# One program from the first instruction: a decoder layer's attention phase whose weight split and first batch share one block

### What is the reference?

```python
def _layernorm(x, axis=-1, eps=1e-05): ...

def _L0_attn_ref(x, Wq, Wk, Wv, Wo):       # x is (32, 128, 1024) float32, 32 heads of 32, 8 key heads
    q = (x @ Wq.T).reshape(b, t, H, DH).transpose(0, 2, 1, 3)
    k = (x @ Wk.T).reshape(b, t, HKV, DH).transpose(0, 2, 1, 3)
    v = (x @ Wv.T).reshape(b, t, HKV, DH).transpose(0, 2, 1, 3)
    q = q * cos + _rotate_half(q) * sin
    k = k * cos + _rotate_half(k) * sin
    scores = einsum(q, k) / sqrt(DH), causal mask, softmax
    ctx = jnp.einsum('bhgtk,bhkd->bhgtd', attn, v)
    out = ctx.reshape(b, H, t, DH).transpose(0, 2, 1, 3).reshape(b, t, E)
    return out @ Wo.T

x = x + _L0_attn_ref(_layernorm(x), Wq, Wk, Wv, Wo)
x = x + _L0_xattn_ref(_layernorm(x), ctx_4096, ctx_4096, ...)   # second phase
x = x + _L0_ffn_ref(_layernorm(x), ...)                         # second phase
```

### What was edited?

The two blocks of the attention phase become one. The sync engine issues the load of batch 0 first, then the small weights, the wqkv chunks, batch 0's context, the tables and the wo chunks. VectorE normalises batch 0 around the maxima of the wqkv chunks. The largest value of a matrix is spread over the partitions by a TensorE transpose and a VectorE maximum instead of GpSimd's all-reduce. The weights are loaded into the tensors that will hold their halves, two chunks behind, so that the split of chunk k waits for the low part of chunk k-2. TensorE multiplies batch 0 by each wqkv chunk as soon as its low part is there, into three banks at once, and turn 0 has no projection of its own. The maxima of wo come from ScalarE in turn 0 (a bound: the sum of absolute values of each row of a chunk); wo is split in turn 1, interleaved with its softmax work, on ScalarE (output_high) and VectorE (output_low). From turn 2 on nothing differs.

```diff
+        wqkv = sb("wqkv", [P, KC + 2, 2 * NQKV], FP16)
+        wo = sb("wo", [P, KC + 2, 2 * E], FP16)
+        wqkv_hi, wqkv_lo = wqkv[:, 0:KC, 0:NQKV], wqkv[:, 0:KC, NQKV:2 * NQKV]
+        wo_hi, wo_lo = wo[:, 0:KC, 0:E], wo[:, 0:KC, E:2 * E]
+        in_qkv = [wqkv[:, k + 2, :].bitcast(FP32) for k in range(KC)]
+        in_o = [wo[:, k + 2, :].bitcast(FP32) for k in range(KC)]
...
+        staging = prob[:, :, :, :].rearrange("p k g t -> p (k g t)")
+        swq, swk = staging[:, 0:XO], staging[:, XO:2 * XO]
+        swv = staging[:, 2 * XO:3 * XO].rearrange("p (q c) -> p q c", c=P)
+        swo = staging[:, 3 * XO:4 * XO].rearrange("p (q c) -> p q c", c=P)
+        chunk_max = sb("chunk_max", [P, 2, KC])
+        spill = probt[:, :, :].rearrange("p k t -> p (k t)").bitcast(FP16).rearrange("p (k t) -> p k t", t=E)
...
-        def walk(eng, run, weights=None):
-
-            run(-1, True, False, False, False, False)
-            if weights:
-                weights()
+        def walk(eng, run, begin, after=None):
+
+            begin()
             run(0, True, True, False, False, False)
+            if after:
+                after()
             run(1, True, True, True, False, False)
             run(2, True, True, True, True, False)
...
+            def begin():
+                load_x(0)
+                for dst, src in ((id32[:, :], d["ident"]), (swq, d["xwq_t"]), (swk, d["xwk_t"]),
+                                 (swv, d["xwv"].rearrange("(q p) c -> p q c", p=P)),
+                                 (swo, d["xwo_t"].rearrange("(q p) o -> p q o", p=P))):
+                    sp.dma_start(dst, src).then_inc(s_xw, 16)
+                for k in range(KC):
+                    sp.dma_start(in_qkv[k], d["wqkv_t"][k * P:(k + 1) * P, :]).then_inc(s_w[k], 16)
+                load_ctx(0)
+                for dst, src in ((mask_sb, "mask"), (cos_in, "cos"), (sin_in, "sin_signed")):
+                    sp.dma_start(dst[:, :], d[src]).then_inc(s_tab, 16)
+                for k in range(KC):
+                    sp.dma_start(in_o[k], d["wo_t"][k * P:(k + 1) * P, :]).then_inc(s_wo_in, 16)
+                for dst, src in (("bo", "bo"), ("gain", "g")):
+                    sp.dma_start(shared[dst][:, :], d[src]).then_inc(s_vec, 16)
...
+                if isinstance(i, int) and i == 0:
+                    output_bound(0)
+                    output_bound(1)
...
+                if isinstance(i, int) and i == 0:
+                    output_bound(4)
+                    output_bound(5)
+                    output_bound(6)
+                    output_bound(7)
...
                     xnt_high(i + 1, 1)
-
-            def weights():
+                if isinstance(i, int) and i == 1:
+                    output_high(7)
+
+            def begin():
+                act.wait_ge(s_xpow, 1)
+                nc.scalar.activation(shared["wq_hi"][:, :], swq, ACT.Identity, scale=small[:, 6:7]).then_inc(s_xwhi, 1)
+                nc.scalar.activation(shared["wk_hi"][:, :], swk, ACT.Identity, scale=small[:, 7:8]).then_inc(s_xwhi, 1)
+                xnt_high(0, 0)
+                xnt_high(0, 1)
+                act.wait_ge(s_pow, 1)
                 for k in range(KC):
-                    nc.scalar.activation(wo_hi[:, k, :], stage_o[k], ACT.Identity, scale=wup[:, 1:2]).then_inc(s_wohi, 1)
-
-            walk(act, run, weights)
+                    if k > 1:
+                        act.wait_ge(s_wlo, k - 1)
+                    nc.scalar.activation(wqkv_hi[:, k, :], in_qkv[k], ACT.Identity, scale=wup[:, 0:1]).then_inc(s_whi, 1)
+
+            def output_bound(k):
+                act.wait_ge(s_wo_in, 16 * KC)
+                nc.scalar.activation(spill[:, k, :], in_o[k], ACT.Abs, accum_out=chunk_max[:, 1, k:k + 1]).then_inc(s_osum, 1)
+
+            def output_high(k):
+                if k == 0:
+                    act.wait_ge(s_pow, 2)
+                if k > 1:
+                    act.wait_ge(s_wolo, k - 1)
+                nc.scalar.activation(wo_hi[:, k, :], in_o[k], ACT.Identity, scale=wup[:, 1:2]).then_inc(s_wohi, 1)
+
+            walk(act, run, begin)
...
                 if soft:
                     masked_max(c, 0)
                     masked_max(c, 1)
+                if isinstance(i, int) and i == 1:
+                    output_power()
+                if soft:
                     masked_max(c, 2)
                     masked_max(c, 3)
...
                     masked_max(c, 6)
+                if isinstance(i, int) and i == 1:
+                    output_low(0)
...
+                if isinstance(i, int) and i == 1:
+                    output_low(5)
+                if isinstance(i, int) and i == 0:
+                    after()
+                    output_max()
                 if ln:
                     ctx_max(i + 1)
                     xnt_low(i + 1, 0)
+                if isinstance(i, int) and i == 1:
+                    output_low(6)
                 if back:
...
+            def begin():
+                ln_statistics(0)
+                ln_moments(0)
+                dve.wait_ge(s_xw, 80)
+                nc.vector.tensor_reduce(small[:, 0:1], swq, AX.X, ALU.max, apply_absolute_value=True).then_inc(s_xmax, 1)
+                nc.vector.tensor_reduce(small[:, 1:2], swk, AX.X, ALU.max, apply_absolute_value=True).then_inc(s_xmax, 1)
+                ln_scale(0)
+                ln_rows(0)
+                dve.wait_ge(s_xspread, 1)
+                then_next(nc.vector.tensor_reduce(small[:, 2:4], acc[2][:, 0:2 * P].rearrange("p (n t) -> p n t", t=P), AX.X, ALU.max))
+                then_next(nc.vector.tensor_scalar(small[:, 4:6].bitcast(I32), small[:, 2:4].bitcast(I32), 0x7F800000, None,
+                                                  ALU.bitwise_and))
+                then_next(nc.vector.tensor_scalar(small[:, 4:6], small[:, 4:6], P_LEAST, None, ALU.max))
+                then_next(nc.vector.reciprocal(small[:, 6:8], small[:, 4:6]))
+                nc.vector.tensor_scalar(small[:, 6:8], small[:, 6:8], W_UP, None, ALU.mult).then_inc(s_xpow, 1)
+                dve.wait_ge(s_xpow, 1)
+                nc.vector.tensor_scalar(shared["scale_q"][:, :], small[:, 4:5], 1.0 / (LN_UP * W_UP), None, ALU.mult)
+                nc.vector.tensor_scalar(shared["scale_k"][:, :], small[:, 5:6], 1.0 / W_UP, None, ALU.mult)
                 for k in range(KC):
-                    dve.wait_ge(s_wohi, k + 1)
-                    nc.vector.scalar_tensor_tensor(wo_lo[:, k, :], stage_o[k], wup[:, 1:2], wo_hi[:, k, :],
-                                                   ALU.mult, ALU.subtract).then_inc(s_wolo, 1)
-
-            walk(dve, run, weights)
+                    dve.wait_ge(s_w[k], 16)
+                    nc.vector.tensor_reduce(chunk_max[:, 0, k:k + 1], in_qkv[k], AX.X, ALU.max,
+                                            apply_absolute_value=True).then_inc(s_chunk, 1)
+                    if k == 0:
+                        dve.wait_ge(s_u, 1)
+                        for half in range(2):
+                            nc.vector.tensor_copy(shared["u"][:, half:XH:2, :],
+                                                  scores[:, 2 + half, :].rearrange("p (q c) -> p q c", c=P)).then_inc(s_utaken, 1)
+                        nc.vector.tensor_copy(shared["id16"][:, :], id32[:, :])
+                        nc.vector.tensor_copy(shared["idh"][:, :], id32[:, :])
+                    if k == 2:
+                        xnt_low(0, 0)
+                        xnt_low(0, 1)
+                    if k == 3:
+                        dve.wait_ge(s_xwhi, 2)
+                        then_next(nc.vector.scalar_tensor_tensor(shared["wq_lo"][:, :], swq, small[:, 6:7], shared["wq_hi"][:, :],
+                                                                 ALU.mult, ALU.subtract))
+                    if k == 4:
+                        then_next(nc.vector.scalar_tensor_tensor(shared["wk_lo"][:, :], swk, small[:, 7:8], shared["wk_hi"][:, :],
+                                                                 ALU.mult, ALU.subtract))
+                dve.wait_ge(s_chunk, KC)
+                nc.vector.tensor_reduce(wmax[:, 0:1], chunk_max[:, 0, :], AX.X, ALU.max).then_inc(s_wmax, 1)
+                dve.wait_ge(s_tab, 48)
+                for src, up in ((cos_in, cos_up), (sin_in, sin_up)):
+                    nc.vector.tensor_scalar(up[:, :], src[:, :], QK_UP / (LN_UP * W_UP), None, ALU.mult)
+                dve.wait_ge(s_wspread, 1)
+                power(0)
+                ctx_max(0)
+                for k in range(KC):
+                    dve.wait_ge(s_whi, k + 1)
+                    nc.vector.scalar_tensor_tensor(wqkv_lo[:, k, :], in_qkv[k], wup[:, 0:1], wqkv_hi[:, k, :],
+                                                   ALU.mult, ALU.subtract).then_inc(s_wlo, 1)
+                nc.vector.tensor_scalar(scale_s[:, 0:1], wpow[:, 0:1], DH ** -0.5 / QK_UP ** 2, wpow[:, 0:1],
+                                        ALU.mult, ALU.mult)
```

(130 more changed lines are left out.)

160 lines of the change are left out of this document (14 added, 146 removed).

### What does the profiler show before the change?

How to read it: one execution, slowest core, us unless ns; L and a number is a source line. 1 busy time by engine, 2 the same in 40 slices (tenths; PEclk the granted TensorE clock), 3 DMA queues, 4 the chain that set the end, 5 groups by cost and what they waited for, 6 DMA issues and landing times.

```text
span 2704.1 us, 52216 instructions
## 1 busy us (share of the span) xinstructions
PE 2543.1 (94%) x15856; PEld 1440.3 (53%) x15856; DVE 2109.8 (78%) x4261; ACT 1709.3 (63%) x4247; POOL 1159.9 (43%) x907
## 2 busy tenths in 40 slices
PE   0899999999999999986899999999999999999995
PEld 0455555555555555542455556555555555555552
DVE  6877777777777777762688888888888888888884
ACT  2655666665556666652676776767667676776763
POOL 0334444444444444441235444453544445344452
PEclk9999999999999999997999999999999999999997
DMA  4222222222222222221411111111111111111110
GB/s 189 63 87 78 85 82 81 93 93 93 93 84 79 90 74 91 93 71 55 175 48 47 47 55 54 47 47 47 47 50 59 47 47 47 47 47 56 53 40 16
DMA packets 54254, 188.78 MB, mean 70 GB/s; under 512 B 6336, under 2 KB 7616, under 8 KB 54208
## 3 DMA queue, kind: packets, MB, share of 16 engines
q1 hardware_dynamic: 54208, 188.21, 20.1%
HBM read 121.05 MB, written 67.14 MB: 70 GB/s over the span
## 4 chain that ended last, share of the span: by engine, by line
PE 48%; ACT 2%; issue 1%; DVE 1%; POOL 1%; DMA 0%; POOLq 0%; SPq 0%; DVEq 0%; ACTq 0%
PE bk L1849 8%; PE ba L1811 8%; PE bt L1801 4%; PE bt L1790 4%; PE bk L1767 2%; PE bu L1832 2%; PE bk L1769 2%; PE bk L1768 2%; PE bk L1856 2%; PE bq L1753 2%; PE bq L1754 2%; PE bq L1755 2%; PE ba L1832 2%; ACT codet L1329 1%; PE ba L1838 1%
## 5 line engine op out<-in xcount | busy, mean ns | idle before, releaser
L1226 POOL TENSOR_TENSOR qe<-qe,qinv 128x512 f32<-128x512 f32 x256 | 282.9, 1110 | 693.1 <-DVE qinv L1490 693.1
L514 ACT ACTIVATE prob<-prob,negmax 128x128 f32<-128x128 f32 x1024 | 396.1, 390 | 230.6 <-DVE negmax L635 230.4
L462 POOL TENSOR_TENSOR prob<-prob,rsum 128x512 f32<-128x512 f32 x256 | 318.1, 1262 | 501.9 <-DVE rsum L639 501.9
L1300 ACT COPY kext<-bt 128x512 f32<-128x512 f32 x256 | 149.4, 583 | 250.8 <-PE ba L1811 137.5
L522 ACT COPY probt<-scores 128x512 f32<-128x512 f32 x256 | 147.5, 591 | 184.7 <-PE scores L929 184.6
L1811 PE MATMUL ba<-kext,cxt 128*128 128x512 f32 x512 | 251.6, 593 | 1.6 <-ACT kext L1300 1.6
L1496 DVE TENSOR_REDUCE kneg<-bk 128x1 f32<-128x1024 f32 x128 | 156.7, 1224 | 104.3 <-PE bk L1769 103.9
L1849 PE MATMUL bk<-qet,gm 128*128 128x512 f32 x512 | 230.4, 593 | 2.1 <-issue 1.4
L1305 ACT ACTIVATE qe<-qe,x_scale_q 128x512 f32<-128x512 f32 x256 | 186.3, 728 | 42.7 <-DVE qe L1479 42.7
L1486 DVE TENSOR_REDUCE qsum<-qe 128x8 f32<-128x512 f32 x256 | 173.9, 679 | 41.6 <-ACT qe L1305 41.6
L857 PE MATMUL acc<-wqkv_hi,xnt_hi 128*128 128x512 f16 x512 | 195.7, 382 | 1.2 <-DVE xnt_lo L698 1.2
(11 more groups left out here) (209 smaller groups left out, 6345.0 us busy)
## 6 DMA issues: line engine op xcount, KB each, us to landing
cx_dram<-cx_out SPq DMA_DIRECT2D x32, 513.0 KB, 6.5
cx_all<-cx_dram SPq DMA_DIRECT2D x32, 513.0 KB, 3.5
xa<-x SPq DMA_DIRECT2D x32, 512.0 KB, 3.9
cx_in<-ctx SPq DMA_DIRECT2D x32, 512.0 KB, 4.5
xres<-x SPq DMA_DIRECT2D x32, 512.0 KB, 4.6
x_dram<-x SPq DMA_DIRECT2D x32, 512.0 KB, 2.9
xn_dram<-xn_all SPq DMA_DIRECT2D x32, 512.0 KB, 2.9
x_xn<-xn_dram SPq DMA_DIRECT2D x32, 512.0 KB, 4.5
```

The costliest lines, as they stand in the source:

```text
L462: nc.gpsimd.tensor_tensor(prob[:, k], prob[:, k], rsum[:, k].unsqueeze(2).to_broadcast([P, NG, P]), ALU.mult).then_inc(s_norm, 1)
L514: last = nc.scalar.activation(prob[:, k, g, :], prob[:, k, g, :], ACT.Exp, bias=negmax[:, k, g:g + 1], accum_out=psums[:, k, g:g + 1])
L1226: nc.gpsimd.tensor_tensor(e, e, qinv[:, r, :].unsqueeze(2).to_broadcast([P, XH, XD]), ALU.mult).then_inc(S["q_norm"], 1)
```

### How long did it take before?

| | |
|---|---|
| time before, median of 3 | 2706.96 us (2705.89 to 2708.79) |
| profiled execution, its own time | 2705.9 us |
| its span | 2704.1 us |
| busy share of the span: PE, DVE, ACT, POOL | 94%, 78%, 63%, 43% |
| instructions | 52216 |
| mean DMA rate | 70 GB/s |

### What was predicted before the run?

The prediction took the attention phase's uncovered start chain, set mostly by VectorE, as the bound. It summed 38.5 - 12.5 - 11 = 15 us gained, allowed 1 more for waits, and forecast 2693 us, range 2683 to 2704.

### Faster or slower?

Faster: a run takes 0.53% less time than it did.

The changed kernel took 2691.16 us (median of 5, 2688.69 to 2693.25) against 2705.89 us of the kernel before (median of 5); the ratio is 0.9947, with a 95% interval of 0.9935 to 0.9958. Its profiled execution took 2688.69 us with a span of 2686.9 us. The instructions went from 52216 to 52223, so hardly any work was removed; it was moved.

A forecast was written before the change was run, and what follows sets the result against it.

The forecast's parts named there:

- The first low part: Start of wqkv's split on VectorE: near 35 us instead of 37.37, with about 5.5 us of batch 0's work ahead.
- The earlier end of batch 0's projection: Start of the attention phase: batch 0 projected near 55 us instead of 93.54, 38.5 us earlier.
- The projection: Batch 0 on TensorE: needs 18.1 us as before, more than the eight low parts do.
- What turn 0 gives back: Turn 0: first masked score 18 us after the projection instead of 5.5, as work loses its cover; 12.5 us lost.
- What turn 1 gives back: Turn 1: wo's low parts, 9.7 us, and 1.3 for the power on nearly full VectorE lengthen it by 11 us.
- 1 for waits: Allowance of 1 us more for waits between the interleaved halves of wo.
- The way to 2714 us: Strongest opposing case: TensorE idling in batch 0's projection, 9 us more, and VectorE and ScalarE waiting 12 us in turn 1.
- the sum: Start-up and turns 0 and 1: 38.5 - 12.5 - 11 = 15 us gained, with 1 us more allowed for waits.

### Why was the prediction right?

**The main cause.** Batch 0's projection ends 40.6 us sooner (at 52.9 instead of 93.5 us), and 24.6 us of that are given back in turns 0 and 1, by the rotations and output-weight work that used to lie under it or ahead of it. That leaves 16.1 us in the profiled executions; the medians differ by 14.7 us (2705.89 and 2691.16), and the 1.4 us between the two figures are within the spread of single executions (4.6 us). Two parts of the earlier start were undone, and their prices measured: with the projection made to wait for the whole split the kernel took 2703.04 us, 11.9 us more; with batch 0's load and normalisation put behind the split as well it took 2710.64, another 7.6 us, and so was slower than the kernel before (ratio 1.0022, 1.0012 to 1.0032). The other 20.4 us of the earlier start (75.46 us for the first matmul before, 55.07 in that last run) were not undone one by one, but the two traces show where they lie. The first low part started at 37.37 before and at 30.73 in that run, 6.6 us. The eight low parts took 22.0 us before, with the maxima of wo between them, and 13.9 in that run, 8.1 us. From their end to the first matmul it was 16.1 us and is 10.4, 5.7 us, of which GpSimd's late start, told below, is 4.2. VectorE's timeline of the kernel before, with its wait for wo's load and the last low part:

```profile
36.24 1.22 DVE L198 TENSOR_REDUCE chunk_max<-prob 128x1 f32<-128x1024 f32 x1 [8.59 <-DMA probt<-wo_t]
...
57.56 1.81 DVE L258 SCALAR_TENSOR_TENSOR wqkv_lo<-stage_qkv,wup,wqkv_hi 128x1536 f16<-128x1536 f32 x1
```

**The earlier end of batch 0's projection** was put at 38.5 us and was 40.6. The first low part was put near 35, with 5.5 us of batch 0's work ahead of ScalarE's first high part, and stood at 33.93: the high parts started 4.6 us later than before (32.32 against 27.68), 3.2 of it for batch 0, since with batch 0 behind the split they started at 29.12. The projection took 17.0 us (35.89 to 52.89) where 18.1 were taken over from before. That 1.1 us is luck and order more than foresight: 8 matmuls instead of 11 ran at the slower pace (starts 0.43 us apart, then 0.22), a count that differs between executions, which is some 0.6 us, and the handover now follows the first of the three banks instead of the last, some 0.4 us. What made the step safe was to compare a matmul chunk with a low part: eight low parts last 13.93 us, less than the projection, so TensorE, once started, was fed all the time.

**What turn 0 gives back** was put at 12.5 us and was 11.4: the first masked score came 16.9 us after the projection's end (69.78 - 52.89) instead of 5.5 (99.05 - 93.54). The reason held too: ScalarE's eight bounds of wo stood ahead of the next batch's high halves, and VectorE waited 4.41 us for them. With the same bounds moved to ScalarE's idle stretch behind the wqkv split, turn 1 started 4.7 us sooner and the kernel took 2686.79 us, 4.4 less. No run undoes the rest of the 11.4, but the traces show it: VectorE's rotations of the queries, its context work and the next batch's statistics ran between the first and the last bank before (first row) and run behind the handover now (second row), 5.7 us, and the first scores are waited for 1.29 us instead of 0.22.

```profile
85.91:93.54 7.63, 7.63 (x38) 3.58 (x36) 5.64 (x14) 1.15 (x1) 4.06 (x3) 1.00 0.22 48
52.89:58.58 5.69, 1.51 (x8) 0.89 (x7) 5.52 (x13) 4.11 (x7) 3.57 (x2) 0.79 0.11 17
```

**What turn 1 gives back** was put at 11 us plus 1 for waits and was 13.2: 38.9 us from masked score to masked score instead of 25.7. The same stretch before and after (VectorE's busy time is the third of the five):

```profile
99.05:124.72 25.67, 24.51 (x191) 14.34 (x193) 23.20 (x49) 20.17 (x79) 13.24 (x12) 1.00 0.24 68
69.78:108.64 38.86, 30.65 (x195) 16.69 (x193) 34.24 (x63) 28.36 (x87) 15.25 (x12) 0.81 0.19 55
```

VectorE's busy time grew by 11.0 us, as forecast, and its idle time by 2.1, where 1 was allowed: it waited 2.87 us for one high part of wo. With the projection made to wait, or batch 0 put behind the split, the same turn took 38.0 us, so 0.8 of the 13.2 is not the price of this turn's own work. With seven low parts left out it took 30.6 us and the kernel 2685.77 us, 5.4 less than the changed kernel. That VectorE was full there (14.10 of 15.00 us busy in a stretch of this turn before the change) was the line that decided it: work put into a full engine lengthens the turn by its own time. With the bounds moved and the seven low parts left out the kernel took 2679.65 us, 11.5 us less than the changed one, so the two prices add.

**The way to 2714 us**, the prediction's strongest case against itself, needed TensorE to idle in batch 0's projection, which it did not, and 12 us of waits between the high and low parts of wo in turn 1, of which there were 2.9.

**What was missed** is the clock behind the holes: the sum has no term for it. TensorE idled for half of turn 0 and at the end of turn 1, its granted clock was 0.54 and 0.69 there, and it entered turns 1 and 2 at the lower of its two levels (1.2 GHz instead of 2.4). Matmuls that only filled the holes, with a result that nobody reads, brought the clock back to 1.00; at the entry to turn 1 the projection's matmuls then started 0.22 us apart instead of 0.43. That shortened turn 0 by 1.3 us (15.6 instead of 16.9 from the handover) and turn 2, which TensorE sets, from 36.7 to 35.0 us, and the kernel took 2688.31 us, 2.9 less than the changed one, with ranges that overlap. The Trainium skill, "TensorE: Matmul & The Clock Gate", section "What's actually happening", says that an idle TensorE falls to half its clock and that activity releases it. By that rule, the trace agrees: 0.54 in the stretch with the holes, 1.00 with them filled. Against the kernel before, turn 2 lost only 0.5 us (36.7 against 36.2).

By the start of turn 2 the profiled execution was 16.1 us ahead, where the sum had 14: 2.1 us more gained, 1.1 less and 1.2 more given back than forecast. The median came 14.7 us below the kernel before's, so the forecast of 2693 met 2691.16 more closely than its terms did: luck took part in it.

### What carries over to other kernels?

A start-up chain can cost the longest of its parts instead of their sum, once they overlap: put the first batch's data ahead of the weights and let the multiplication follow the weights chunk by chunk. Here the early batch alone was worth 7.6 us and the overlap another 11.9; without the overlap this change gained nothing that can be told from zero (ratio 0.9994, 0.9984 to 1.0003), and with the early batch undone too it lost 5.5 us, since what turns 0 and 1 give back stayed. Work moved out of a start-up comes due where it lands, so look for an engine's idle stretch and not merely a later turn: the same eight bounds on the same engine cost 4.4 us less when they ran 10 us earlier, under the projection. And a hole in TensorE can cost again in the next stage, if TensorE sets that stage: filling the holes took 1.8 us off the 36.7 of turn 2.

### What did the runs show of the hardware?

GpSimd's first small power operation of the attention phase waited for nothing that the profile shows, for 4.3 us, in the kernel before: its input was ready at 66.10 us (VectorE's last statistic, 65.95 plus 0.15), and it began at 70.41.

```profile
57.73 1.84 POOL L161 PARTITION_ALL_REDUCE wmax_all<-wmax  x1 [30.85 <-DVE wmax L203]
60.91 0.10 POOL L446 MEMSET minus_half<- 128x1 f32 x1 [1.34 <-POOLq L111]
70.41 0.59 POOL L477 TENSOR_TENSOR rstd<-moments,minus_half 128x1 f32<-128x1 f32 x1 [9.40 <-issue]
```

In the changed kernel it began 0.15 us after its input (6.11 against 5.81 plus 0.15), and with batch 0 after the split again 0.16 us after it (50.05 against 49.74 plus 0.15). The change took away both the all-reduces and the block's start in front of it, so which of them made the wait stays open; its end is part of the gain, some 4.2 us, and was in nobody's sum.

How many matmuls run slowly before the clock rises differs between executions: 8 at the start of batch 0's projection in one profile, 13 in another of a kernel that is the same up to there, which moved everything behind it by 1.3 us. It could be one part of the spread of 4.6 us between executions of the changed kernel.

The clock column can read 1.00 while the matmuls run at the slower pace, so the starts must be read beside it. In the kernel before, the matmuls of batch 0's projection start 0.43 us apart from 75.46 to 80.13 us and 0.22 from there on, but the column has 1.00 for all of it; in the changed kernel it has 0.54 for the same slow start. The two stretches, before and changed:

```profile
75.40:80.00 4.60, 4.54 (x11) 1.65 (x12) 4.24 (x5) 4.60 (x6) 0.00 (x0) 1.00 0.00 0
35.80:39.40 3.60, 3.51 (x9) 1.33 (x10) 3.60 (x3) 3.29 (x3) 0.00 (x0) 0.54 0.08 31
```

VectorE's and GpSimd's instructions on tiles in SBUF held each other up, and in the pairs below the one that began second took longer. From the timelines of VectorE and of GpSimd in turn 1 of the changed kernel:

```profile
86.05 1.27 DVE L888 SCALAR_TENSOR_TENSOR wo<-wo,wup 128x1024 f16<-128x1024 f32 x1
...
86.21 2.25 POOL L345 TENSOR_TENSOR roped<-rope_a,rope_b 128x512 f32<-128x512 f32 x1 [4.21 <-DVE rope_b L588]
...
99.44 1.48 POOL L349 TENSOR_TENSOR prob<-prob,rsum 128x512 f32<-128x512 f32 x1
...
99.95 2.05 DVE L888 SCALAR_TENSOR_TENSOR wo<-wo,wup 128x1024 f16<-128x1024 f32 x1
```

The low part of wo at 86.05 took its usual 1.27 us, and GpSimd's sum that began 0.16 us behind it took 2.25, where the same sum took 1.26 at 54.32. The low part at 99.95 began behind GpSimd's multiply of 99.44 and took 2.05 us. VectorE's normalising instruction, which has one tile as input, took 1.15 us at 59.59, 0.12 us behind a GpSimd sum, and 0.81 at 10.10 with GpSimd idle. The Trainium skill, "GPSIMD Engine Reference", section "1. Specifications", says that GpSimd shares its SBUF interfaces with VectorE and contends with VectorE instructions in a mode that uses two ports or with two SBUF inputs, which a low part has. By that rule, the trace agrees; no run here separates it.
